# The first tile's 48 dense products in the graph stage of a four-layer graph network, and the low parts of the dense weights on GpSimd

**Profiler page.** The page is one execution under the profiler, slowest core; times in us unless marked ns, Lnnn a source line. Parts: engine busy times, 40 slices in busy tenths (PEclk is TensorE's granted clock), DMA queues, the critical chain, the costliest instruction groups (busy, mean ns, idle before and its releaser), DMA issues.

```text
span 1499.1 us, 17781 instructions
## 1 busy us (share of the span) xinstructions
PE 1409.7 (94%) x6845; PEld 1143.0 (76%) x6845; DVE 782.1 (52%) x1359; ACT 424.5 (28%) x716; POOL 254.9 (17%) x309
## 2 busy tenths in 40 slices
PE   3887999959999999799999999999999999999995
PEld 3886888836666666688888888888888888888884
DVE  6997777538888988544347621401133333401343
ACT  7862323246666664211101100210200100201000
POOL 3000000057777672100000100100010100000000
PEclk9997999969999999999999999999999999999998
DMA  1666344456655652422136533220075543400352
GB/s 44 186 181 216 99 106 145 100 150 218 173 169 171 200 168 59 162 101 106 43 113 238 176 147 134 86 98 0 5 250 194 203 136 112 148 0 0 112 191 90
DMA packets 101988, 195.95 MB, mean 131 GB/s; under 512 B 26856, under 2 KB 61465, under 8 KB 101905
## 3 DMA queue, kind: packets, MB, share of 16 engines
q1 hardware_dynamic: 77434, 121.01, 26.9%
q0 software_dynamic: 22800, 73.61, 14.2%
q10 hardware_dynamic: 1670, 0.21, 0.1%
HBM read 140.86 MB, written 53.92 MB: 130 GB/s over the span
## 4 chain that ended last, share of the span: by engine, by line
PE 57%; DVE 1%; DMA 0%; issue 0%; POOL 0%; DVEq 0%; ACT 0%
PE layers_y_ps L1934 35%; PE layers_y_ps L1955 18%; PE layers_turn_ps L1918 2%; PE layers_up_ps L1901 2%; PE layers_y_ps L1971 1%; DMA x_d<-fetched_x 0%; DVE layers_w_lo L2089 0%; DVE layers_y L2133 0%; PE layers_y_ps L1979 0%; DVE layers_y L603 0%; DVE layers_ln_stats L597 0%; PE layers_turn_ps L1889 0%; DVE layers_parts_lo L2106 0%; DVEq L598 0%; PE layers_y_ps L1889 0%
## 5 line engine op out<-in xcount | busy, mean ns | idle before, releaser
L1955 PE MATMUL layers_y_ps<-layers_parts_hi,layers_counts 128*128 128x512 f32 x464 | 143.0, 389 | 0.0
L1955 PE MATMUL layers_y_ps<-layers_parts_lo,layers_counts 128*128 128x512 f32 x464 | 142.9, 389 | 0.0
L1934 PE MATMUL layers_y_ps<-layers_w_hi,layers_parts_hi 128*128 128x512 f32 x400 | 125.4, 395 | 0.0
L1934 PE MATMUL layers_y_ps<-layers_w_lo,layers_parts_hi 128*128 128x512 f32 x400 | 123.2, 389 | 0.0
L1934 PE MATMUL layers_y_ps<-layers_w_hi,layers_parts_lo 128*128 128x512 f32 x400 | 123.2, 389 | 0.0
L515 POOL DMA_INDIRECT attention_got<-xl_d,attention_src x104 | 106.9, 1028 | 41.9 <-issue 28.9
L1955 PEld LDWEIGHTS layers_y_ps<-layers_parts_lo,layers_counts 128*128 128x128 f32 x464 | 87.1, 188 | 18.1
L1955 PEld LDWEIGHTS layers_y_ps<-layers_parts_hi,layers_counts 128*128 128x128 f32 x464 | 87.0, 188 | 17.9
L2106 DVE SCALAR_TENSOR_TENSOR layers_parts_lo<-layers_y_ps,layers_parts_hi 128x1024 fp32r<-128x1024 f32 x16 | 19.6, 1225 | 145.1 <-ACT layers_parts_hi L2050 145.1
L1360 PE MATMUL attention_mix_ps<-attention_weighted,attention_hot 128*110 128x260 f32 x368 | 95.1, 382 | 0.0
L1327 PE MATMUL attention_row_ps<-attention_bent,edges_att_rows 128*128 128x512 f32 x184 | 94.6, 597 | 0.0
(11 more groups left out here) (341 smaller groups left out, 2816.1 us busy)
## 6 DMA issues: line engine op xcount, KB each, us to landing
layers_counts<-counts_d SPq DMA_DIRECT2D x30, 640.0 KB, 4.0
layers_rest<-x_d SPq DMA_DIRECT2D x23, 512.0 KB, 4.0
self_d<-layers_y POOLq DMA_DIRECT2D x20, 512.0 KB, 5.3
x_d<-layers_y POOLq DMA_DIRECT2D x19, 512.0 KB, 2.9
fetched_x<-x_d SPq DMA_DIRECT2D x17, 512.0 KB, 3.7
fetched_raw<-in_L_gnn_W_self POOLq DMA_DIRECT2D x16, 512.0 KB, 5.8
fetched_raw<-in_L_gnn_W_neigh POOLq DMA_DIRECT2D x16, 512.0 KB, 8.7
heads_dst_wide<-in_dst_held SPq DMA_DIRECT2D x13, 512.0 KB, 3.8
```

The costliest lines, as they stand in the source:

```text
L1934: last = nc.tensor.matmul(y_ps[n % 2][:, a:a + HALF], rows_in[t][:, k * P:(k + 1) * P], w[k][:, a:a + HALF], start=(k == 0 and p == 0), st ...
L1955: last = nc.tensor.matmul(y_ps[n % 2][:, a:a + HALF], counts[c % 2][:, k, :], part[k][:, a:a + HALF], start=(k == 0 and part is hi), stop= ...
```

**Starting point.**

| what | before |
|---|---|
| median of the runs | 1500.5 us |
| the profiled execution: its own time, and its span | 1500.86 us, 1499.1 us |
| busy share of the span: PE, DVE, ACT, POOL | 94%, 52%, 28%, 17% |
| granted clock of PE, 94 to 112 us, 112 to 125 us, 125 to 150 us | 0.99, 0.50, 0.86 |
| PE busy in 94 to 112 us, 112 to 125 us, 125 to 150 us | 14.49, 10.48, 19.93 us |
| starts of VectorE's marking of keys, batches 26 to 28 (build_key_hot) | 109.83, 112.47, 115.12 us |
| counting of one batch on PE (8 products of 128x110), at 107.76 us and at 113.64 us | 1.07, 1.93 us |
| last degree read, first operation of the front (front_xt_hi on ScalarE) | 126.11, 127.85 us |
| tile 0: front_y<-front_y_ps starts; its last write (the normalised tile) ends | 141.91, 146.22 us |
| share of the chain that ended last: PE | 57% |

**Task.**

```python
x: [1250, 1024] f32;  src, dst: [21250] (sorted by dst);  edge_weight: [21250]
W = zeros((1024, 1024)).at[row, col].add(weight)      # row, col = edge_index: the weight of layer 0
x = layernorm(x + x @ W.T + L0_bias)                  # layer 0: the front's dense products
x = layernorm(x + gat(x, edge_index, ...))            # layer 1: down, Wl, Wr from the front, then attention
x = layernorm(x + gcn(x, edge_index, ...))            # layer 2
x = layernorm(x + sage(sage(x)))                      # layer 3
```

**Modification.** The eight blocks of `w_lo` are subtracted by GpSimd in the graph stage, as each `w_hi` comes; so is the low part of tile 0's input. Tile 0's input is rounded by ScalarE once the first 24 batches are done (its high and low parts lie where `src_weight` was). TensorE takes the 24 steps (48 products) of tile 0 in `build_graph`: four steps after each of the batches 24 to 27, and the last eight after the last degrees, into `first_ps`, which the front's turning uses afterwards. The front's loops begin at tile 1, VectorE's `finish(0)` reads `first_ps`, the inputs of tiles 0 and 1 are both loaded in the graph stage, and `pick` is made in the front, not in the setup. The diff, cut:

```diff
-            nc.vector.tensor_scalar(g["pick"][:, :, :],
-                                    g["iota"][:, 0:QUADS * HEADS].unsqueeze(2).to_broadcast([P, QUADS * HEADS, PART]),
-                                    row[:, :], None, ALU.is_equal)
...
     high_at = [at + 3 for at in weights_at]
+    first_steps = [(part, k) for part in range(3) for k in range(KB - 1)] + [(part, KB - 1) for part in range(3)]
+    STEPS = 4
     rounds = nc.values_load(g["rounds"][0:1, 0:1], min_val=1, max_val=CELL_ROUNDS)
...
-        src_weight = [m.sb(f"src_weight{s}", [P, 2 * BATCH, P]) for s in range(2)]
+        src_weight = [m.at(f"src_weight{s}", [P, 2 * BATCH, P], place) for s, place in enumerate(first_at)]
...
+        turn_ps = [first_ps[:, s * HALF:(s + 1) * HALF] for s in range(2)]
         degree_ps = m.ps("degree_ps", [P, 2, PAIR])
...
             gather_fields(nc, g, edge_fields, next_landed)
+            for k in range(KB):
+                if k == KB - 1:
+                    pool.wait_ge(first_high, 1)
+                    nc.gpsimd.tensor_tensor(first_lo[:, :, :], xt[0][:, :, :], first_hi[:, :, :].bitcast(F32),
+                                            ALU.subtract).then_inc(first_low, 1)
+                pool.wait_ge(w_high, k + 1)
+                nc.gpsimd.tensor_tensor(w_lo[:, k, :], w_lo[:, k, :].bitcast(F32), w_hi[:, k, :].bitcast(F32),
+                                        ALU.subtract).then_inc(w_low, 1)
             pool.wait_ge(next_landed, 16)
 
...
 
-            sp.dma_start(xt_first[:, :, :].rearrange("p b n -> p (b n)"), rows(xt_d, 0))\
-                .then_inc(first_ready, 16)
+            for n in range(2):
+                sp.dma_start(xt[n][:, :, :].rearrange("p b n -> p (b n)"), rows(xt_d, n)).then_inc(first_ready, 16)
             for b in range(BATCHES):
                 if b < WEIGHT_BATCHES:
                     sp.wait_ge(weight_out, b + 1)
...
-                nc.scalar.activation(w_hi[:, k, :], w_lo[:, k, :].bitcast(F32), ACT.Copy)
+                nc.scalar.activation(w_hi[:, k, :], w_lo[:, k, :].bitcast(F32), ACT.Copy).then_inc(w_high, 1)
+
+            def split_first():
+                act.wait_ge(first_ready, 32)
+                act.wait_ge(cells_done, WEIGHT_BATCHES)
+                nc.scalar.activation(first_hi[:, :, :], xt[0][:, :, :], ACT.Copy).then_inc(first_high, 1)
...
                     weigh_hot(b)
+                if b == WEIGHT_BATCHES:
+                    split_first()
...
 
+            def multiply_first(steps):
+                for n in steps:
+                    part, k = first_steps[n]
+                    if n == 0:
+                        pe.wait_ge(first_high, 1)
+                    if part == 0:
+                        pe.wait_ge(w_high, k + 1)
+                    if part == 1 and k == 0:
+                        pe.wait_ge(first_low, 1)
+                    if part == 2:
+                        pe.wait_ge(w_low, k + 1)
+                    held, weight = ((first_hi, w_hi), (first_lo, w_hi), (first_hi, w_lo))[part]
+                    for a in range(0, FEAT, HALF):
+                        last = nc.tensor.matmul(first_ps[:, a:a + HALF], held[:, k, :], weight[:, k, a:a + HALF],
+                                                start=(n == 0), stop=(n == len(first_steps) - 1))
+                if steps[-1] == len(first_steps) - 1:
+                    last.then_inc(first_multiplied, 1)
+
             pe.wait_ge(weight_kept, 1)
             for b in range(BATCHES + 1):
                 if b < BATCHES:
                     add_cells(b)
+                if WEIGHT_BATCHES <= b < BATCHES - 1:
+                    multiply_first(range((b - WEIGHT_BATCHES) * STEPS, (b - WEIGHT_BATCHES + 1) * STEPS))
                 for pair in range(BLOCKS // 2):
                     if pair_at[pair] + COUNT_LAG + 1 == b:
                         add_degrees(pair)
             for pair in range(BLOCKS // 2):
                 if pair_at[pair] + COUNT_LAG + 1 > BATCHES:
                     add_degrees(pair)
+            multiply_first(range((BATCHES - 1 - WEIGHT_BATCHES) * STEPS, len(first_steps)))
+            pe.wait_ge(first_multiplied, 1)
 
 
...
-        xt_hi = [m.sb(f"xt_hi{u}", [P, KB, P], F32R) for u in range(2)]
-        xt_lo = [m.sb(f"xt_lo{u}", [P, KB, P], F32R) for u in range(2)]
-        xt = [xt_first, m.sb("xt1", [P, KB, P])]
+        xt_hi = [first_hi, m.sb("xt_hi1", [P, KB, P], F32R)]
+        xt_lo = [first_lo, m.sb("xt_lo1", [P, KB, P], F32R)]
         yt_hi = m.sb("yt_hi", [P, KB, P], F32R)
...
-            load_turned(1)
             load_plain(0)
...
-                        pe.wait_ge(s["xt_lo_ready"], tile + 1)
-                    if part == 2 and tile == 0:
-                        pe.wait_ge(s["w_lo_ready"], k + 1)
+                        pe.wait_ge(s["xt_lo_ready"], tile)
...
-            for tile in range(BLOCKS + 2):
+            pe.sem_inc(s["multiplied"], 1)
+            for tile in range(1, BLOCKS + 2):
...
 
-            split_x(0)
+            split_x(1)
             load_table(nc, g, ACT.Sqrt)
...
                 dve.wait_ge(s["multiplied"], tile + 1)
-                nc.vector.tensor_tensor(y[:, u, :], y_ps[:, :], x[:, u, :], ALU.add).then_inc(s["y_ps_free"], 1)
+                nc.vector.tensor_tensor(y[:, u, :], (y_ps if tile else first_ps)[:, :], x[:, u, :], ALU.add)\
+                    .then_inc(s["y_ps_free"], 1)
...
                 nc.vector.memset(g["att_rows"][:, :, :], 0.0)
+                nc.vector.tensor_scalar(g["pick"][:, :, :],
+                                        g["iota"][:, 0:QUADS * HEADS].unsqueeze(2)
+                                        .to_broadcast([P, QUADS * HEADS, PART]), row[:, :], None, ALU.is_equal)
                 nc.vector.tensor_copy(g["node"][:, :], node_i[:, :])
...
 
-            split_x(0)
-            for k in range(KB):
-                nc.vector.tensor_tensor(w_lo[:, k, :], w_lo[:, k, :].bitcast(F32), w_hi[:, k, :].bitcast(F32),
-                                        ALU.subtract).then_inc(s["w_lo_ready"], 1)
...
                 w_lo = m.sb("w_lo", [P, KB, FEAT], F32R, side="right")
-                xt_first = m.sb("xt_first", [P, KB, P], side="right")
+                xt = [m.sb(f"xt{n}", [P, KB, P], side="right") for n in range(2)]
+                first_hi = m.sb("first_hi", [P, KB, P], F32R, side="right")
+                first_at = [nc.sbuf_top]
+                first_lo = m.sb("first_lo", [P, KB, P], F32R, side="right")
+                first_at.append(nc.sbuf_top)
+                first_ps = m.ps("first_ps", [P, FEAT])
```

More of the change, by code:

```diff
@@ L79, in half_line, with at @@
         return self.sb(f"gap{self.gaps}", [P, LINE // 2], side=side)
+    def at(self, name, shape, offset, dtype=F32):
+        return self.nc.alloc_sbuf_tensor_at(f"{self.stage}_{name}", shape, dtype, offset=offset)
     def ps(self, name, shape):
@@ L256, in load_table, with build_graph @@
     nc.scalar.activation(g["table_loaded"][:, :], g["one"][:, :], function)
-def build_graph(nc, g, edge_fields, wt_d, w_hi, w_lo, xt_first, xt_d):
+def build_graph(nc, g, edge_fields, wt_d, w_hi, w_lo, xt, first_hi, first_lo, first_at, first_ps, xt_d):
     COUNT_LAG = 1
@@ L273, in build_graph @@
         key, part, weight = (fields[:, :, n].bitcast(F32) for n in range(FIELDS))
-        src_high = m.sb("src_high", [CELLS, CELL_VIEW], I32)
+        scratch = m.sb("scratch", [P, CELL_VIEW], I32)
+        src_high = scratch[0:CELLS, :]
         edge_key = m.sb("edge_key", [P, CELLS, 2])
@@ L279, in build_graph @@
         src_hot = [m.sb(f"src_hot{s}", [P, 2 * BATCH, P], F32R) for s in range(2)]
-        src_weight = [m.sb(f"src_weight{s}", [P, 2 * BATCH, P]) for s in range(2)]
+        src_weight = [m.at(f"src_weight{s}", [P, 2 * BATCH, P], place) for s, place in enumerate(first_at)]
         ones = m.sb("ones", [P, P], F32R)
-        unread = m.sb("unread", [P, 2, P])
+        unread = scratch[:, :].bitcast(F32).rearrange("p (j n) -> p j n", j=2)
         count_ps = [m.ps(f"count_ps{s}", [P, BATCH * CELL_COLS]) for s in range(2)]
         weight_ps = [m.ps(f"weight_ps{s}", [CELL_COLS, BATCH * P]) for s in range(2)]
-        turn_ps = [m.ps(f"turn_ps{s}", [P, HALF]) for s in range(2)]
+        turn_ps = [first_ps[:, s * HALF:(s + 1) * HALF] for s in range(2)]
         degree_ps = m.ps("degree_ps", [P, 2, PAIR])
@@ L295, in build_graph @@
         raw_ready = m.sems("raw_ready", KB)
-        first_ready = m.sem("first_ready")
+        first_ready, first_high, first_low, w_high, w_low, first_multiplied = (
+            m.sem(n) for n in "first_ready first_high first_low w_high w_low first_multiplied".split())
         block = m.block(gpsimd_works=True)
@@ L332, in _ @@
                                      g["counts_t"][:, :, j * P:(j + 1) * P].bitcast(F32)).then_inc(counts_stored, 16)
-            sp.wait_ge(first_ready, 16)
+            sp.wait_ge(first_ready, 32)
             sp.wait_ge(counts_stored, 16 * BLOCKS)
@@ L339, in _ @@
```

(45 more changed lines are left out.)

**After the run.** Change in run time: +0.43%.

The change made the kernel slower: 1506.83 us (median of 8 runs, 1505.79 to 1509.76) against 1500.51 us (median of 8, 1499.81 to 1501.74); ratio 1.0043, 95% interval 1.0033 to 1.0054.

The account below looks back on a forecast made before the run. VectorE's marking bounds the last graph batches, then TensorE's tile 0 products the front. Tile 1's products start 12 us earlier, but the bias and TensorE's waits leave 4 to 5 us: 1496.0 us, between 1490.5 and 1500.5.

Parts of the forecast that it names:

- the products between the batches: Graph stage: four steps, eight products, fit between batches at about 1.95 us; the last eight steps, 3.9 us, follow the last degrees.
- the clock: End of the graph stage: with TensorE kept busy its clock should hold, so the degrees cost 1.44 us instead of 2.50.
- VectorE's 9.17 us of low parts leave the front: Front: VectorE's 9.17 us of low parts leave it, along with tile 0's 12.8 us of products.
- the other side: Graph stage: GpSimd's subtraction, over 5 us or slowing VectorE, delays batches from 25; front 8 us later, about 1504 us; slower 0.09.
- VectorE marks back to back to the end: Last batches of the graph stage: VectorE paces them, marking without gaps at 2.65 us a batch.
- TensorE's end at 128.5: End of the graph stage: TensorE finishes at 128.5 against 125.36 before.
- the front's beginning near 130: Front: its first operation comes at about 130 against 127.85 before.
- The gain that was to reach the front's steady part: Front: 4 to 5 us of gain reach the steady part, with tile 0's front_yt_lo ending at 150.4 to 151.4 against 155.10.
- hang on the bias: Front: tile 0's normalisation depends on the bias, issued near 130.4 and landing 5.5 to 6.7 us later, giving 136 to 137.
- TensorE waits twice: Front: TensorE has two waits, leaving a gain of 4 to 5 us for the steady part.
- The mask `pick`: Setup to front: the moved pick was off the path; no size was given.

**Why the prediction was wrong.**

The forecast was 1496.0 us, between 1490.5 and 1500.5; the kernel took 1506.83 us against 1500.51.

**The main cause.** The kernel became slower because GpSimd's nine subtractions of 128x1024 held VectorE, which paces the graph stage by marking the edges as one-hot rows: nine markings waited for the end of one and took 1.8 to 3.4 us each instead of 1.1 or 1.2. That is 12.6 us over the stage. With the subtractions cut to one column, everything else of the change in place, the kernel took 1492.7 us against 1506.8 (the low parts are left out there); with eight of the nine subtractions alone put into the kernel before, it took 1509.8 us (1507.9 to 1514.4) against 1500.3.

**The step that failed.** The sum put what GpSimd's subtractions take from VectorE at nothing; they took 12.6 us. The prediction costed the products between the batches, the clock and the front, and let "VectorE's 9.17 us of low parts leave the front" as if they went nowhere. Its sentence on the other side did name a GpSimd operation that "takes over 5 us, or slows VectorE", with 1504 us and a front 8 us later, at a chance of 0.09. The subtraction took 2.35 us alone, under half of that bound; the slowing happened nonetheless, from the first subtraction at 49 us on, not from batch 25, and the front began 16.1 us later. What that sentence described, products that wait for a late low part and run at half the clock, did occur, but only about 1.1 us of the delay shows there. The rows of before held a warning that was not priced: VectorE was busy for 53.73 of the 54.00 us from 40 to 94 us, so little of what takes its time there could be hidden. That VectorE marks back to back to the end, as the prediction had it, holds up to batch 27: the last batch's marking started 3.68 us after the one before it, behind a wait for the degrees, and VectorE was busy for 8.57 of the 13 us from 112 to 125 us.

The Trainium skill, "SBUF — State Buffer", section "Who interferes with whom", states this as a rule: a VectorE instruction with two SBUF inputs contends with a GpSimd instruction that reads SBUF, not with one that only writes it. The Trainium skill, the same page, section "SBUF: two separate sides", adds that whichever of the two starts first keeps the shared ports for its whole instruction while the other blocks. The trace agrees on the contention: markings with two SBUF inputs, met by a subtraction, ended 0.9 to 1.1 us behind its end, additions with a PSUM input were unchanged at 602 and 681 ns, and an iota had no effect. On who goes first it agrees but once: a marking that started at 118.74 went ahead of a subtraction that had started at 118.51 and was itself held.

**TensorE's end at 128.5 and the front's beginning near 130 were right for the products alone.** With each subtraction of GpSimd cut to one column the last product ended at 127.80 and the front began at 129.03. The granted clock was 1.00 from 112 to 125 us, as forecast, and eight products took 2.09 us of a batch (1.95 forecast). In the changed kernel the front began at 143.94, 16.1 us later than before: 12.6 us are held markings, 1.2 to 2.2 us the products (the fronts at 129.03 and, with iotas in place of the subtractions, at 130.05), and 1.3 to 2.3 us are left. Of those, 1.1 us is VectorE's wait for the degrees, 1.83 us instead of 0.75: the products ahead of them had waited 3.11 us for the low part of tile 0's input and ran at the slow clock. The rest was not traced.

**The gain that was to reach the front's steady part, 4 to 5 us, was right in its mechanism and a little small.** Tile 0's normalisation did hang on the bias: VectorE waited 3.13 us for it with the one-column subtractions. The bias landed 5.0 us after its issue, not 5.5 to 6.7 (6.7 is the bias's own time before; 5.5 is that of the down weights), and tile 0's last turned low part (front_yt_lo) ended at 148.91 (forecast 150.4 to 151.4, before 155.10), so that 6.2 us were gained there. The whole kernel gained 7.6 us. In the changed kernel the delay shrinks in the same way: from 8.7 us at tile 2 to 8.0 at the front's end (about 303 us before) and 6.5 at about 730 us, while the lead of the one-column kernel grows from 6.2 to 6.9 and 8.4 us. Both share this gain of about 2.2 us behind tile 2, which the prediction did not have; its cause stays open. The first stretch of the front is the same in both: 19.90 and 19.88 us from its first operation to the end of front_yt_lo, against 27.25 before; in the changed kernel that gives back 7.35 of the 16.1 us.

**That TensorE waits twice in the new front was right**: 2.64 us before the turn of tile 0, and 0.67 us before its down products, in the changed kernel. **The mask `pick`, moved from the setup into the front,** was taken to be off the path; no run tested it alone.

**What to carry to other kernels.**

An engine that helps has to be priced by what it takes from the one that is full. Before work goes from a full VectorE, or beside it, to GpSimd, look at where the inputs of both lie: here 2.35 us of a GpSimd subtraction cost VectorE 1.4 us on average (12.6 over nine), no less than VectorE's own 1.22 us for the same work. With all nine on VectorE, in the graph stage, the kernel took 1506.80 us (two runs near 1502.6, four near 1507), against 1506.83 with GpSimd. Look for such a cost in the mean duration of the busy operations, not among the waits.

The move of the products itself paid: with the subtractions cut to one column, which leaves the low parts out, the kernel took 1492.7 us against 1500.3. The stage that took the products had room on TensorE, which was busy for 13.30 of the 21 us from 107 to 128 us, at a mean granted clock of 0.61. A kernel that moves the products and leaves the low parts of the weights where VectorE has slack was not run.

**What the runs showed of the hardware.**

The hold between GpSimd's subtractions and VectorE's markings goes both ways and lasts to the end of the operation that is ahead. A marking of 1.06 us, started at 95.19 inside a subtraction that ended at 96.79, ended at 97.73. A subtraction that takes 2.35 us alone took 3.68 us when it started at 118.51, inside a marking: that one ran to 118.80 and the next to 119.95, and the subtraction ended 2.24 us after it.

After idle time TensorE's next work ran at the slow clock: eight products took 2.09 us where they followed the counts closely, and 3.49 us behind the 3.11 us wait, with the granted clock at 0.50 (1.2 GHz) from 125.3 to 130 us and at 1.00 again from 131.9.
